# Two key tiles at a time in a cross-attention loop

## The chip, the cores and the metric

The kernel runs on one core of a Trainium2 chip. The metric is the device time of one execution in microseconds (us). The names of the engines are those of the profile: PE is TensorE (PEld its weight loads), DVE is VectorE, ACT is ScalarE, POOL is GpSimd, SP is SyncE, which here only issues DMAs.

## The reference

A gated cross-attention block is followed by a mixture of experts. The attention is the part that matters here (batch 8, 512 queries, 1024 keys, 16 heads of 64, float32):

```
x = x + tanh(g_xattn) * xattn(layernorm(x), ctx)
x = x + tanh(g_ffn) * moe(layernorm(x))          # 64 experts, 8 chosen, and a shared one

def xattn(latents, context):
    lat, ctx = layer_norm(latents), layer_norm(context)
    q = heads(lat @ Wq)
    k, v = heads(ctx @ Wkv)
    k = rope(k, cos, sin)
    a = softmax(clip(q @ k.T / 8, -11, 11))
    return (a @ v) @ Wo + bo
```

## The kernel before

The attention stage works on pairs of heads: 8 batches with 8 pairs each, 64 pairs, in a loop whose first two batches are written out and whose last six are a hardware loop. A pair takes eight steps, c = 0 to 7, one for each tile of 128 keys. In one step three pairs are in flight: the keys and queries of pair g are projected (`project`), pair g - 1 gets its scores and value products (`attend`), and pair g - 2 is divided by its softmax denominator, multiplied by Wo and added to the rows (`tail`). p is the number of the pair in its batch, m = p % 4 its place in a group of four; the values of four pairs are projected together, one tile (`value_tile`) in some of the steps.

Each engine runs its own list of instructions in order, and they meet by semaphores. In step c PE does, in this order: the scores of tile c (six matmuls, two heads side by side on 64 rows each), in some steps a value projection into `ps_v` (six matmuls on the full array), a projection of keys (steps 0 and 4) or of queries (step 2) into `ps_k`, and the product of the clipped exponentials of tile c - 2 with the values into `ps_o` (two heads side by side on 64 columns each). In step 1 comes the denominator (`s_den`) into `ps_y`, in steps 5 and 7 a half of the output product with Wo, into `ps_y` as well. The last pair of a batch also transposes the next batch's rows in steps 3 to 7.

The scores have two buffers in PSUM (`c % 2`), the exponentials `e` four in SBUF (`c % 4`). A score tile goes to ACT (exponential), to POOL (the clip, as bounds of the exponential), to DVE (running sum `e_sum`) and back to PE (value product). A half of the keys goes from `ps_k` to ACT (four copies that swap halves, `k_sw`), DVE (products with cosine and sine), POOL (sum), ACT (rounded copy, `s_khi`), DVE (the rest, `s_klo`). The queries go from `ps_k` to ACT (`s_qe`) and DVE (`s_qlo`). `ps_k`, `ps_y`, `k_c` and `k_sw` have one buffer each: `s_cos` and `s_qlo` tell PE that `ps_k` is free, `s_add` (written by `add_result` on DVE) that `ps_y` is.

DVE also carries the routing of the batch before (`route`, in steps of nearly every pair) and the layer norms of the next batch; POOL carries, in the last six batches, five indirect DMAs (`scatter`) in each of the pairs 1 to 6, in steps 0, 1, 4, 5 and 7, and two in pair 7. SP loads the weights of the next pair: `wqk` behind `s_k`, `wv` behind `s_vp`, `wo` behind `s_out`.

Of the kernel before, what the change touches and what calls it, by code (L numbers as in the profile page):

```python
# [11 lines left out]
P = 128  # L12
# [694 lines left out]
def attention(nc, pers, rope, ins, wqk_dram, wv_dram, xs_dram, slots_dram, gates_dram, router):  # L707


    with ExitStack() as ctx:  # L710
# [56 lines left out]
        OUT = {5: 0, 7: 1}  # L767
# [110 lines left out]
        def _(pe):  # L878
# [10 lines left out]

            def step(g, m, c, project, attend, b=None, p=None):  # L890
# [3 lines left out]
                if attend:  # L894
                    pe.wait_ge(s_exp, 1 + g * 8 + c)
                    if c == 0:
                        pe.wait_ge(s_qlo, 1 + g)
                        pe.wait_ge(s_klo, 1 + g * 2)
                    if c == 4:
                        pe.wait_ge(s_klo, 2 + g * 2)  # L900
                    for part, (kp, qp) in enumerate(((0, 0), (0, 1), (1, 0))):
                        for hh in range(2):
                            rows = slice(hh * DH, (hh + 1) * DH)
                            mm = pe.matmul(scores[:, c % 2, hh * N:(hh + 1) * N], k_t[rows, att, kp, c * P:(c + 1) * P],  # L904
                                           q_t[rows, att, qp, :], start=(part == 0), stop=(part == 2))
                    mm.then_inc(s_scores, 1)
# [12 lines left out]
                tile = value_tile(m, c) if project else None  # L919
                if tile is not None:  # L920
                    quad = g // 4
                    if tile == 0:
                        pe.wait_ge(wv_loaded, quad * 16 + 16)
                    if tile == 0 and p == 0:
                        pe.wait_ge(s_affine, 1 + (b + 1) * CHUNKS)
                    pe.wait_ge(s_v, 1 + quad * 8 + tile)
                    k = 0
                    for cc in range(C2):
                        for a, bb in ((0, 0), (0, 1), (1, 0)):
                            mm = pe.matmul(ps_v[:], ctx_t[:, a, cc, tile * P:(tile + 1) * P], wv[:, bb, cc],  # L930
                                           start=(k == 0), stop=(k == 5))
                            k += 1
                    mm.then_inc(s_vp, 1)

                if project and c in (0, 4):
                    half = c // 4
                    if c == 0:
                        pe.wait_ge(w_loaded[jj], (g - jj) // 2 * 16 + 16)
                    else:
                        pe.wait_ge(s_qlo, 2 + g)  # L940
                    pe.wait_ge(s_cos, 1 + g * 2 + half)
                    k = 0
                    for cc in range(C2):
                        for a, bb in ((0, 0), (0, 1), (1, 0)):
                            mm = pe.matmul(ps_k[:], wqk[:, jj, bb, cc, 1], ctx_t[:, a, cc, half * N:(half + 1) * N],  # L945
                                           start=(k == 0), stop=(k == 5))
                            k += 1
                    mm.then_inc(s_k, 1)

                if project and c == 2:  # L950
                    pe.wait_ge(s_cos, 2 + g * 2)
                    k = 0
                    for cc in range(C2):
                        for a, bb in ((0, 0), (0, 1), (1, 0)):
                            mm = pe.matmul(ps_k[:], wqk[:, jj, bb, cc, 0], lat_t[:, a, cc, :],
                                           start=(k == 0), stop=(k == 5))
                            k += 1
                    mm.then_inc(s_q, 1)

                if attend if c >= 2 else tail:  # L960
                    tile = (c + 6) % 8
                    buf = (m + 3 if c >= 2 else m + 2) % 4
                    pe.wait_ge(s_clip, 1 + g * 8 + c)
                    if c == 2:
                        pe.wait_ge(s_oraw, g + 1)
                    if m == 2 and c == 1:
                        pe.wait_ge(s_v, 1 + (g // 4 + 1) * 8)
                    for hh in range(2):
                        mm = pe.matmul(ps_o[hh * DH:(hh + 1) * DH, :], v[:, tile, buf, hh * DH:(hh + 1) * DH],  # L969
                                       e[:, tile % 4, hh * N:(hh + 1) * N], start=(tile == 0), stop=(tile == 7))  # L970
                    mm.then_inc(s_pv, 1)

                if c == 1 and tail:
# [5 lines left out]
                    mm.then_inc(s_den, 1)  # L979
# [957 lines left out]
```

## Time and profile before

| | |
|---|---|
| median of 3 runs | 2500.61 us (2500.23 to 2509.32) |
| span of the profiled execution, first to last instruction | 2497.7 us |
| PE busy | 2279.6 us (91%) |
| DVE busy | 2022.6 us (81%) |
| POOL busy | 1733.2 us (69%) |
| ACT busy | 1541.5 us (62%) |
| mean granted clock of TensorE | 0.968 of full speed |

The device time is the span and what lies around it, start and end of the program. Busy times are those of the whole run; the attention stage is one part of it (the scores run from 66.2 to 1884.5 us), and the expert stage behind it is another. A busy time counts compute instructions; the time that an engine spends on issuing a DMA is not counted, nor what it waits for a semaphore. Granted clock 1.00 is 2.4 GHz, 0.50 is 1.2 GHz.

### The profile page before, as it was taken

Reading aid. Unit: us, or ns where it says so; the run is one execution under the profiler, and the core shown is the slowest. Engines: PE = TensorE matmul, PEld = TensorE weight load, DVE = VectorE, ACT = ScalarE, POOL = GpSimd, SP = SyncE. Lnnn points to the kernel's source line nnn. Section 1 sums busy time; section 2 is a strip of 40 time slices with the busy share of each in tenths; the row PEclk is TensorE's granted clock in tenths of the full one; section 3 lists DMA queues with packets and bytes.
Section 4 is the critical chain, followed back from the end, with each engine's and each line's share of the span. In section 5 each row is a group of like instructions: output and inputs, shape, how many; then the busy total and the mean of one; then the engine's idle time right before and its main releaser. Section 6 shows DMA issues by size and latency. Waiting matters only on the chain. (4 is left out here: it accounts for less than half of the span.)

```text
span 2497.7 us, 40655 instructions
## 1 busy us (share of the span) xinstructions
PE 2279.6 (91%) x11366; PEld 1272.1 (51%) x11366; DVE 2022.6 (81%) x3507; ACT 1541.5 (62%) x2620; POOL 1733.2 (69%) x1515
## 2 busy tenths in 40 slices
PE   3999999999999999999999999999997989999990
PEld 2444445444444444454444444444443668987770
DVE  4778787988988898888889888988896757788883
ACT  4667666756676666667666766665662337766660
POOL 2777685588868886877798688868874700277776
PEclk9999999999999999999999999999998999999995
DMA  9533443111211111111111121111114447799994
GB/s 343 192 127 123 144 154 123 39 62 47 73 48 60 43 60 62 64 60 52 58 47 60 46 74 47 60 48 62 51 52 158 160 150 259 262 327 316 331 321 131
DMA packets 163057, 305.76 MB, mean 122 GB/s; under 512 B 19763, under 2 KB 99059, under 8 KB 160115
## 3 DMA queue, kind: packets, MB, share of 16 engines
q1 hardware_dynamic: 134706, 235.40, 27.6%
q0 software_dynamic: 24576, 67.14, 8.2%
q8 instruction: 105, 1.72, 0.3%
q14 instruction: 150, 1.22, 0.2%
q10 hardware_dynamic: 3520, 0.27, 0.1%
HBM read 172.99 MB, written 129.76 MB: 121 GB/s over the span
## 5 line engine op out<-in xcount | busy, mean ns | idle before, releaser
L1140 POOL TENSOR_SCALAR e<-e 128x1024 f32<-128x1024 f32 x512 | 707.7, 1382 | 319.2 <-ACT e L1048 265.9
L1048 ACT ACTIVATE e<-scores 128x1024 f32<-128x1024 f32 x512 | 525.0, 1025 | 425.9 <-PE scores L904 382.2
L1288 DVE TENSOR_TENSOR e_sum<-e_sum,e 128x1024 f32<-128x1024 f32 x384 | 590.6, 1538 | 100.6 <-POOL e L1140 100.3
L969 PE MATMUL ps_o<-e,v 128*64 128x512 f32 x2048 | 558.8, 624 | 7.9 <-POOL e L1140 7.9
L904 PE MATMUL scores<-q_t,k_t 64*128 64x512 f32 x3072 | 503.7, 433 | 15.5 <-issue 9.7
L904 PEld LDWEIGHTS scores<-q_t,k_t 64*128 64x128 f32 x3072 | 253.2, 188 | 376.4 <-issue 288.2
L1883 POOL DMA_INDIRECT more<-results_in_blocks,index x256 | 246.7, 964 | 247.3 <-DMA results_in_blocks<-more 165.5
L1066 ACT ACTIVATE k_sw<-ps_k 32x512 f32<-32x512 f32 x512 | 301.7, 589 | 53.9 <-PE ps_k L945 48.5
L1120 POOL DMA_INDIRECT rows_in_blocks<-room,r_index_now x192 | 257.4, 1340 | 48.9 <-issue 47.9
L1132 POOL TENSOR_TENSOR k_c<-k_c,k_sw 128x512 f32<-128x512 f32 x128 | 192.6, 1505 | 46.7 <-DVE k_sw L1273 43.9
L945 PE MATMUL ps_k<-ctx_t,wqk 128*128 128x512 f32 x768 | 215.2, 416 | 1.0 <-DVE ctx_t L1164 0.3
L930 PE MATMUL ps_v<-wv,ctx_t 128*128 128x512 f32 x768 | 212.7, 412 | 2.4 <-ACT v L1059 2.4
L969 PEld LDWEIGHTS ps_o<-e,v 128*64 128x64 f32 x2048 | 102.1, 135 | 190.5 <-issue 157.5
L1800 PE MATMUL ps_out<-down_all,room 128*128 (+1 forms) x640 | 194.0, 385 | 2.3 <-DVE room L1858 1.4
L930 PEld LDWEIGHTS ps_v<-wv,ctx_t 128*128 128x128 f32 x768 | 134.8, 188 | 72.2 <-issue 45.5
L945 PEld LDWEIGHTS ps_k<-ctx_t,wqk 128*128 128x128 f32 x768 | 137.3, 192 | 65.9 <-issue 39.2
L1825 DVE SCALAR_TENSOR_TENSOR x<-more,gate,x 128x256 f32<-128x256 f32 x256 | 123.1, 481 | 50.7 <-DMA more<-results_in_blocks,index 49.5
L1780 PE MATMUL ps_hid<-x_nat,room 128*128 128x128 f32 x1024 | 157.4, 276 | 1.3 <-DVE room L1854 1.2
L1005 PE MATMUL ps_y<-wo,o_n 128*128 128x256 f32 x512 | 148.3, 413 | 11.2 <-DVE x L1211 7.6
L1278 DVE TENSOR_TENSOR k_t<-k_c,k_t 128x512 fp32r<-128x512 f32 x128 | 122.6, 958 | 42.8 <-ACT k_t L1074 42.7
L1005 PEld LDWEIGHTS ps_y<-wo,o_n 128*128 128x128 f32 x512 | 89.3, 195 | 127.7 <-issue 110.3
L1757 ACT ACTIVATE x_nat<-ps_x 128x256 f32<-128x256 f32 x320 | 121.2, 379 | 49.3 <-PE ps_x L1807 45.3
(286 smaller groups left out, 3498.6 us busy)
## 6 DMA issues: line engine op xcount, KB each, us to landing
rows_in_blocks<-room SPq DMA_DIRECT2D x16, 2560.0 KB, 10.7
x_nat<-rows_in_blocks SPq DMA_DIRECT2D x160, 256.0 KB, 5.1
results_in_blocks<-more SPq DMA_DIRECT2D x80, 512.0 KB, 4.1
wqk<-wqk_pairs SPq DMA_DIRECT2D x65, 512.0 KB, 3.5
wv<-wv_quads SPq DMA_DIRECT2D x17, 1024.0 KB, 4.8
x_nat<-in_ctx SPq DMA_DIRECT2D x9, 1024.0 KB, 7.8
wo<-in_L_xattn_Wo SPq DMA_DIRECT2D x66, 128.0 KB, 3.3
down_all<-in_L_ffn_down_w SPq DMA_DIRECT2D x16, 512.0 KB, 6.1
```

Source lines behind the costliest of these rows:

```text
L904: mm = pe.matmul(scores[:, c % 2, hh * N:(hh + 1) * N], k_t[rows, att, kp, c * P:(c + 1) * P], q_t[rows, att, qp, :], start=(part == 0), s ...
L930: mm = pe.matmul(ps_v[:], ctx_t[:, a, cc, tile * P:(tile + 1) * P], wv[:, bb, cc], start=(k == 0), stop=(k == 5))
L945: mm = pe.matmul(ps_k[:], wqk[:, jj, bb, cc, 1], ctx_t[:, a, cc, half * N:(half + 1) * N], start=(k == 0), stop=(k == 5))
L969: mm = pe.matmul(ps_o[hh * DH:(hh + 1) * DH, :], v[:, tile, buf, hh * DH:(hh + 1) * DH], e[:, tile % 4, hh * N:(hh + 1) * N], start=(tile ...
L1005: mm = pe.matmul(ps_y[:, i, :], o_n[:, t * P:(t + 1) * P], wo[:, jj], start=True, stop=True)
L1048: act.activation(e[:, c % 4], scores[:, c % 2], ACT.Exp, scale=SCALE).then_inc(s_exp, 1)
L1066: st = act.activation(k_sw[to], ps_k[of], ACT.Copy)
L1120: pool.indirect_dma_start(xs_dram, bass.IndirectOffsetOnAxis(ap=router.index_now[:, t, k:k + 1], axis=0), router.rows[:, t], None).then_in ...
L1140: pool.tensor_scalar(e[:, c % 4], e[:, c % 4], EXP_HI, EXP_LO, ALU.min, ALU.max).then_inc(s_clip, 1)
L1288: dve.tensor_tensor(total, e[:, 0] if c == 2 else total, e[:, tile % 4], ALU.add).then_inc(s_sum, 1)
L1800: pe.matmul(ps_y[:, i % 4, 0:D], act_g[:, i % 4], w, start=True, stop=True).then_inc(s_dn, 1)
L1883: pool.indirect_dma_start(land[:, k], None, y_dram[0:blocks_of(b, k) * P, :], bass.IndirectOffsetOnAxis(ap=at, axis=0)).then_inc(y_in[k], 16)
```

## The change

Steps go in twos. In an even step PE does the scores of tiles c and c + 1 behind each other, into the two buffers, then the projections; in an odd step it does the value products of two tiles behind each other, those whose scores came two steps earlier. The value projection of a step stands at its end. The second half of the output product moves from step 7 to step 0 of the next pair, between the scores and the key projection; the first half moves from step 5 to step 6.

The other engines keep all their operations and take them in another order:
- ACT: the exponential stands first in its step. The four swap copies are spread: two in step 0 and two in step 1, then one in step 4, two in step 5, one in step 6. The rounded copy of the keys moves from steps 3 and 7 to step 4 and to step 0 of the next pair, the query copy from step 2 to 3.
- DVE: products with cosine and sine move from steps 1 and 5 to 2 and 7, behind the running sum; `add_result` of the first half from step 6 to the end of step 7, of the second half from step 0 to 1; the quotient from step 2 to 3, the low part of the queries from step 2 to 4, that of the keys from steps 4 and 7 to 5 and to step 1 of the next pair.
- POOL: the clip stands first; the sum of the keys moves from steps 2 and 6 to 3 and 7, the two divisions from 3 and 4 to 4 and 5.
- `s_pv` counts two tiles at a time.

The core of the diff (the bodies of the moved projections stay as they were and become functions `project_keys`, `project_queries`, `project_values`, `score_tile`):

```diff
         def value_tile(m, c):
-            if m == 0:
-                return {3: 0, 5: 1, 6: 2, 7: 3}.get(c)
-            if m == 1:
-                return {1: 4, 3: 5, 5: 6, 7: 7}.get(c)
-            return None
+            return {(0, 4): 0, (0, 6): 1, (0, 7): 2, (1, 0): 3, (1, 2): 4, (1, 4): 5, (1, 6): 6, (2, 0): 7}.get((m, c))
...
+            def weighted_values(g, m, c):
+                pe.wait_ge(s_clip, 1 + g * 8 + c)
+                if c == 3:
+                    pe.wait_ge(s_oraw, g + 1)
...
+                for tile in ((c + 5) % 8, (c + 6) % 8):
+                    for hh in range(2):
+                        mm = pe.matmul(ps_o[hh * DH:(hh + 1) * DH, :], v[:, tile, buf, hh * DH:(hh + 1) * DH],
+                                       e[:, tile % 4, hh * N:(hh + 1) * N], start=(tile == 0), stop=(tile == 7))
+                mm.then_inc(s_pv, 1)
...
+                if attend and c % 2 == 0:
+                    score_tile(g, att, c)
+                    score_tile(g, att, c + 1)
+
+                if c == 0 and exists(g - 3):
+                    pe.wait_ge(s_on, 2 + (g - 1) * 2 + 2)
+                    pe.wait_ge(s_add, 2 + (g - 1) * 2 + 1)
+                    for i in range(2):
+                        mm = pe.matmul(ps_y[:, i, :], o_n[:, (2 + i) * P:(3 + i) * P], wo[:, att], start=True, stop=True)
+                    mm.then_inc(s_out, 1)
...
                 if project and c in (0, 4):
+                    project_keys(g, jj, c // 4)
                 if project and c == 2:
+                    project_queries(g, jj)
...
+                if c == 6 and tail:
+                    pe.wait_ge(s_on, 2 + g * 2 + 1)
+                    pe.wait_ge(s_rec, g + 1)
+                    pe.wait_ge(wo_loaded[jj], (g - jj) // 2 * 16 + 16)
...
+                if c % 2 and (attend if c >= 3 else tail):
+                    weighted_values(g, m, c)
...
+            SWAP = {0: (0, 0, 1), 1: (0, 2, 3), 4: (1, 0), 5: (1, 1, 2), 6: (1, 3)}
...
+                if attend:
+                    act.wait_ge(s_scores, g * 8 + c + 1)
+                    act.wait_ge(s_pv, g * 4 + c // 2)
+                    act.wait_ge(s_sum, g * 7 + SUM_READ[c])
+                    act.activation(e[:, c % 4], scores[:, c % 2], ACT.Exp, scale=SCALE).then_inc(s_exp, 1)
+                if attend and c == 0:
+                    act.wait_ge(s_turned, 1 + g * 2)
+                    act.activation(k_t[:, 1 - jj, 0, N:S], k_c[:], ACT.Copy).then_inc(s_khi, 1)
...
+                if project and c in SWAP:
+                    swap_halves(g, c)
...
-                if project and c in (1, 5):
+                if project and c in (2, 7):
                     half = c // 4
...
+                if c == 7 and tail:
+                    add_result(g, 0)
+                if c == 3 and tail:
                     dve.wait_ge(s_seed, g + 1)
...
-                if project and c == 2:
+                if project and c == 4:
                     dve.wait_ge(s_qe, g + 1)
```

## Rows read from the trace of the kernel before

**Rows 1.** PE in order of time: start us, us, what, [idle before].

```profile
1035.43 1.65 PE L955 MATMUL ps_k<-lat_t,wqk 128*128 128x512 f32 x6
...
1060.42 1.65 PE L955 MATMUL ps_k<-lat_t,wqk 128*128 128x512 f32 x6
1062.00 1.08 PE L969 MATMUL ps_o<-e,v 128*64 128x512 f32 x4
1063.01 0.96 PE L904 MATMUL scores<-q_t,k_t 64*128 64x512 f32 x6
1063.90 1.65 PE L930 MATMUL ps_v<-wv,ctx_t 128*128 128x512 f32 x6
```

**Rows 2.** Busy time by stretch (PE, PEld, DVE, ACT, POOL; clock, DMA, GB/s), pair 3.

```profile
1035.00:1060.00 25.00, 23.78 (x118) 10.60 (x116) 22.19 (x27) 16.81 (x26) 22.86 (x19) 1.00 0.15 52
```

**Rows 3.** Groups by line, POOL: busy us, mean ns, idle before.

```profile
L1140 POOL TENSOR_SCALAR e<-e 128x1024 f32<-128x1024 f32 x512 | 707.7, 1382 | 319.2 <-ACT e L1048 265.9 <-DVE index L543 25.6
...
L1120 POOL DMA_INDIRECT rows_in_blocks<-room,r_index_now x192 | 257.4, 1340 | 48.9 <-issue 47.9 <-ACT e L1048 1.0
...
L1142 POOL TENSOR_TENSOR o_n<-o_raw,r_den 128x256 f32<-128x256 f32 x64 | 82.2, 1284 | 5.0
```

**Rows 4.** Single lines, duration in ns: shortest, median, longest.

```profile
L1140 POOL TENSOR_SCALAR e<-e x512: 1031/1361/2114, 68.5 to 1886.4; 128x1024 f32<-128x1024 f32 x171
...
L1120 POOL DMA_INDIRECT rows_in_blocks<-room,r_index_now x192: 996/1146/1948, 508.7 to 1845.4; - x192
...
L1288 DVE TENSOR_TENSOR e_sum<-e_sum,e x384: 1203/1225/2985, 79.8 to 1891.2; 128x1024 f32<-128x1024 f32 x192
```

**Rows 5.** PE in order of time, inside one score tile that starts at 903.90.

```profile
904.24 0.40 PE L904 MATMUL scores<-q_t,k_t 64*128 64x512 f32 x2
...
904.47 0.39 PE L904 MATMUL scores<-q_t,k_t 64*128 64x512 f32 x2
```

**Rows 6.** PE in order of time, two value products behind each other at the stage's end.

```profile
1888.79 1.94 PE L969 MATMUL ps_o<-e,v 128*64 128x512 f32 x8
```

**Rows 7.** PE in order of time, two projections behind each other at the stage's start.

```profile
57.61 1.53 PE L945 MATMUL ps_k<-ctx_t,wqk 128*128 128x512 f32 x6
58.98 1.52 PE L930 MATMUL ps_v<-wv,ctx_t 128*128 128x512 f32 x6
```

**Rows 8.** Groups by line, DVE and ACT: busy us, mean ns, idle before.

```profile
L1288 DVE TENSOR_TENSOR e_sum<-e_sum,e 128x1024 f32<-128x1024 f32 x384 | 590.6, 1538 | 100.6 <-POOL e L1140 100.3
...
L1048 ACT ACTIVATE e<-scores 128x1024 f32<-128x1024 f32 x512 | 525.0, 1025 | 425.9 <-PE scores L904 382.2 <-DVE e_sum L1288 35.7 <-issue 4.4
...
L1066 ACT ACTIVATE k_sw<-ps_k 32x512 f32<-32x512 f32 x512 | 301.7, 589 | 53.9 <-PE ps_k L945 48.5
...
L1273 DVE TENSOR_TENSOR k_sw<-k_sw,sin_t 128x512 f32<-128x512 f32 x128 | 101.6, 794 | 0.0
...
L1211 DVE SCALAR_TENSOR_TENSOR x<-ps_y,minus_gate,x 128x512 f32 (+1 forms) x128 | 95.2, 744 | 41.5 <-PE ps_y L1005 40.1 <-issue 0.7
...
L1272 DVE TENSOR_TENSOR k_c<-ps_k,cos_t 128x512 f32<-128x512 f32 x128 | 87.7, 685 | 35.8 <-ACT k_sw L1066 35.2
...
L1293 DVE SCALAR_TENSOR_TENSOR r_den<-o_n,r_den 128x512 f32<-128x512 f32 x64 | 54.0, 844 | 2.2
```

**Rows 9.** POOL and DVE in order of time, pair 3.

```profile
1036.96 0.29 POOL L102 TENSOR_TENSOR power<-moments,eps 128x2 f32<-128x2 f32 x1
1037.33 0.72 POOL L102 TENSOR_TENSOR power<-power,minus_half 128x2 f32<-128x2 f32 x1
...
1041.00 1.78 DVE L1288 TENSOR_TENSOR e_sum<-e_sum,e 128x1024 f32<-128x1024 f32 x1 [1.79 <-POOL e L1140]
1041.79 3.34 POOL L1140 TENSOR_SCALAR e<-e 128x1024 f32<-128x1024 f32 x2
```

**Rows 10.** PE behind a wait: in order of time, and busy time by stretch.

```profile
1017.47 1.11 PE L320 MATMUL ps_y<-ident,rows_now 128*128 128x128 f32 x4 [3.12 <-DVE rows_now L312]
...
1018.00:1022.00 4.00, 4.00 (x14) 1.31 (x12) 4.00 (x5) 1.62 (x2) 3.75 (x3) 0.50 0.00 0
```

More of the change, by code:

```diff
@@ L888, in _, with score_tile @@
                 turn_rows(n, n)
+            def score_tile(g, att, c):
+                pe.wait_ge(s_exp, 1 + g * 8 + c)
+                if c == 0:
+                    pe.wait_ge(s_qlo, 1 + g)
+                    pe.wait_ge(s_klo, 1 + g * 2)
+                if c == 4:
+                    pe.wait_ge(s_klo, 2 + g * 2)
+                for part, (kp, qp) in enumerate(((0, 0), (0, 1), (1, 0))):
+                    for hh in range(2):
+                        rows = slice(hh * DH, (hh + 1) * DH)
+                        mm = pe.matmul(scores[:, c % 2, hh * N:(hh + 1) * N], k_t[rows, att, kp, c * P:(c + 1) * P],
+                                       q_t[rows, att, qp, :], start=(part == 0), stop=(part == 2))
+                mm.then_inc(s_scores, 1)
@@ new lines, in project_keys @@
+            def project_keys(g, jj, half):
+                if half == 0:
+                    pe.wait_ge(w_loaded[jj], (g - jj) // 2 * 16 + 16)
+                else:
+                    pe.wait_ge(s_qlo, 2 + g)
+                pe.wait_ge(s_cos, 1 + g * 2 + half)
+                k = 0
+                for cc in range(C2):
+                    for a, bb in ((0, 0), (0, 1), (1, 0)):
+                        mm = pe.matmul(ps_k[:], wqk[:, jj, bb, cc, 1], ctx_t[:, a, cc, half * N:(half + 1) * N],
+                                       start=(k == 0), stop=(k == 5))
+                        k += 1
+                mm.then_inc(s_k, 1)
@@ L893, in step @@
                 tail = exists(g - 2)
[L894 to L906, printed above, removed]
+                if attend and c % 2 == 0:
[7 more added lines that the diff above has]
+                    mm.then_inc(s_out, 1)
                 chunk = chunk_at(b, p, c) if project else None
@@ L917, in step @@
                     pe.wait_ge(t_lo, b * CHUNKS + (4 if c == 0 else 6))
[L919 to L933, printed above, removed]
@@ L935, in step @@
-                if project and c in (0, 4):
[L936 to L948, printed above, removed]
@@ L950, in step @@
-                if project and c == 2:
[L951 to L971, printed above, removed]
@@ new lines, in step @@
+                if c % 2 and (attend if c >= 3 else tail):
+                    weighted_values(g, m, c)
+                if c == 1 and tail:
+                    pe.wait_ge(s_add, 2 + g * 2)
+                    pe.wait_ge(s_sum, g * 7 + 4)
+                    for hh in range(2):
+                        mm = pe.matmul(y_flat[hh * DH:(hh + 1) * DH], ones[:], e_sum[:, hh * N:(hh + 1) * N],
+                                       start=True, stop=True)
+                    mm.then_inc(s_den, 1)
@@ L1006, in step @@
+                tile = value_tile(m, c) if project else None
+                if tile is not None:
+                    project_values(g, b, p, tile)
+                if c == 7 and not attend and not project:
+                    pe.wait_ge(s_on, 2 + g * 2 + 2)
+                    pe.wait_ge(s_add, 2 + g * 2 + 1)
+                    for i in range(2):
+                        mm = pe.matmul(ps_y[:, i, :], o_n[:, (2 + i) * P:(3 + i) * P], wo[:, jj], start=True, stop=True)
                     mm.then_inc(s_out, 1)
@@ L1294, in step @@
                                              op0=ALU.subtract, op1=ALU.mult).then_inc(s_rec, 1)
-                if project and c == 2:
+                if project and c == 4:
                     dve.wait_ge(s_qe, g + 1)
```

159 lines of the change are left out of this document (82 added, 77 removed).

## The prediction

> **What bounds the kernel now.** I read the view of busy time over the whole run first, then the order in time of TensorE (PE) in the attention stage, then the groups by line, and last the order in time of GpSimd (POOL) and VectorE (DVE). The attention stage runs from 66 us to about 1,900 us, and only that stage is changed. In it PE shows one group directly behind the other: a query projection starts at 1060.42, the value product behind it at 1062.00, the scores of the next tile at 1063.01, the value projection at 1063.90 [rows 1]. So a projection of six matmuls costs PE 1.58 us, a value product 1.01 us and a score tile 0.89 us, with no wait between them. From query projection to query projection pair 3 of a batch takes 1060.42 - 1035.43 = 24.99 us [rows 1]. A pair without value projections costs about 25 us; one with four of them costs 24.99 + 4 x 1.58 = 31.3 us.
>
> PE is not alone at its limit. In the 25 us of that pair POOL is busy for 22.86 [rows 2], and ahead of each of its five scatters stand 0.27 us of issue that do not count as busy (1.34 in all for five): 24.2 of 25. So in the pairs without value projections POOL is as full as PE; in the others PE alone sets the time.
>
> **What the change gives PE.** Groups of one shape of the array come behind each other. Inside a score tile the matmul pairs follow at 904.24 and 904.47, so at 0.23 us [rows 5]; three such are 0.69, against the 0.89 of a tile that stands between other shapes. A second score tile behind the first saves 0.20, four times a pair: 0.80. Two value products behind each other take 1.94 where one alone takes 1.08, so the second adds 0.86 in place of 1.01 [rows 1, 6]: 0.15 saved, four times: 0.60. A key projection directly followed by a value projection takes 58.98 - 57.61 = 1.37 in place of 1.58 [rows 7]: 0.21 saved. Per four pairs there are 28 full-array groups (8 key, 4 query, 8 output and 8 value), and the new order makes 17 runs of them, so 11 meet a neighbour: 11 x 0.21 / 4 = 0.58 a pair. Together PE loses 0.80 + 0.60 + 0.58 = 1.98 us of work per pair, or 64 x 1.98 = 127 us. That scores behind scores gain like the others is not in the trace; its bounds are 0 and 0.20 a tile, and I take 0.20, since the other two shapes both gain.
>
> The Trainium skill (TensorEngine Tiling (Array Packing), Tiling Modes) says that changing the tiling mode drains TensorE. The trace agrees, with 1.58 against 1.37 [rows 1, 7]. By that rule alone the run would shorten by the 127 us.
>
> **What it costs: a chain.** The scores, exponentials, clips and sums keep their number, and so do the DMAs of the SyncE queue: the load of the next Wo rows now follows the second output product into step 0, and it is needed more than a pair later; the load of Wv waits for the eighth value tile one step longer, with a whole pair to go. These I cost at nothing; they would cost their landing time only if the cover of several steps were gone.
>
> But each engine works its instructions in order, and the new order puts four waits on one loop. I follow it through a plain pair (number 3) from the end of POOL's clip of tile 1 to the same clip a pair later, at the mean durations of the groups by line [rows 3, 8] and the small steps from the order in time [rows 9].
> 1. POOL has two small reciprocal steps (0.29 + 0.72, 1.08 with their gaps), a scatter (0.27 + 1.34) and the clip of tile 2 (1.38): 4.07.
> 2. DVE adds tile 2 (1.54), makes the quotient in two steps (0.69 + 0.84), adds tile 3 (1.54) and only then, in step 4, makes the low part of the queries (0.69): 5.30, so 9.37. For the two passes that read 128x512 out of PSUM I take the 0.69 of the cosine product, which does too.
> 3. PE may overwrite `ps_k` only now: the second key projection waits there, since PE is ready at 6.92 (cosine product done at 1.89, query projection 1.58, two value products 1.87, two score tiles 1.58). It takes 1.65 to its last result: 11.02.
> 4. ScalarE (ACT) has put the exponential of tile 5 behind the first copy of that projection: 0.59 + 1.03 = 1.62, so 12.64.
> 5. POOL clips tile 5 (1.38), finishes the division (1.28), scatters (1.61) and clips tile 6 (1.38): 5.65, so 18.29.
> 6. DVE adds tile 6 (1.54), multiplies by cosine and sine (0.69 + 0.79), and only then adds the first half of the output to the rows (0.74): 3.76, so 22.05.
> 7. PE's second output product, moved behind the first two score tiles of the next pair, overwrites `ps_y` and waits for that; behind it on PE stands the first key projection. 0.86 (it streams as many columns as a value product behind another) + 1.65 = 2.51, so 24.56.
> 8. ACT has put the exponential of tile 1 behind two copies of that projection: 1.18 + 1.03 = 2.21, so 26.77.
> 9. POOL clips tile 1 (1.38): 28.15 us.
>
> So a plain pair takes 28.1 where it took 24.99: +3.1. PE's own work in it is less than before by 1.98, so PE waits for at least 5 us, in three places: for the low queries, for the cosine product that frees `ps_k` for the query projection, and longest for the added output. There PE has done, from 11.02, two value products (1.87), two score tiles (0.89 + 0.69), an output product (1.01), two value products and two score tiles, 11.02 + 7.91 = 18.93, and waits until 22.05: 3.1 us. With the shortest clip, scatter and sum of the run (1.03, 1.00, 1.20) [rows 4] and 0.69 for each pass of DVE over 128x512 the steps are 3.38, 4.47, 1.65, 1.62, 4.61, 3.32, 2.51, 2.21 and 1.03: 24.8 us. These are the two ends. I take the upper, since in the chain DVE's sums run beside POOL's clips, as at 1041.00: a sum took 1.78 there, and two clips 3.34 [rows 9].
>
> The Trainium skill (SBUF — State Buffer, SBUF: two separate sides) says that a DVE instruction with two SBUF inputs and a GpSimd instruction that reads SBUF exclude each other. The trace agrees in direction, with 1.78 against a shortest sum of 1.20 [rows 4, 9].
>
> Value projections add to the loop, because ACT copies each one out ahead of the next exponential. In step 0 (tile 3 of the second pair of four, tile 7 of the third) the copy ends 1.38 + 0.60 after the key projection, 0.80 later than the two swap copies do. In step 4 (first and second pair) it is 1.38 + 0.60 (as a swap copy, over as many columns) - 0.59 = 1.39. In step 2 (second pair) the third exponential waits for the query projection, the value tile and its copy: 1.89 (a sum of 1.20 and the cosine product) + 1.48 + 1.65 + 0.59 + 1.03 + 0.59 for the pass that the quotient needs = 7.23 after the clip, where step 2 of the chain needs it at 5.61: 1.62. So the four kinds of pair take 28.15 + 1.39 = 29.5, 28.15 + 0.80 + 1.62 + 1.39 = 32.0, 28.9 and 28.1, against 31.3, 31.3, 25.0 and 25.0 before: -1.8, +0.7, +3.9 and +3.1, or +5.9 per four pairs and +11.8 per batch. At 24.8 for a plain pair it is -7.4 per four pairs and -14.8 per batch, and POOL's 24.2 us would not allow much less. The pairs with routing work keep their extra cost in my sum: their additional DVE work falls on the chain now, and fell on waits of PE before, as the 3.12 us at 1017.47 shows [rows 10].
>
> Scatters run in the last six of the eight batches; there I count 6 x 11.8 = 71 us. In the first two the loop is shorter by the two scatters (3.2 a pair), so I count no change there. The profiled run spans 2497.7 us; 2.9 us lie around it against the median of 2500.61. 2497.7 + 71 + 2.9 gives 2572, and I say 2570.
>
> **Rivals.** (a) Faster: the chain closes at its shorter durations, and PE's saving shows. It decides at a plain pair of 26.6 us: 4 x 26.6 plus the 6.0 of value copies is what four pairs took before, 112.6. For it speaks that the median sum takes 1.23 and not 1.54, and the median scatter 1.15 and not 1.34 [rows 4]: that takes 3 x 0.31 + 2 x 0.19 = 1.3 off the chain, to 26.8, close to that point. POOL's 24.2 us keep the pairs without value tiles where they are, so of the 127 us only the half in the other pairs is to be had: about 64, and 2435.
> (b) Slower, and the clock falls too: the wait for the added output is 3.1 us in my sum, and after the 3.12 us wait at 1017.47 PE ran at a granted clock of 0.50 from 1018 to 1022 [rows 10], the lower of its two levels (1.2 GHz). If each plain pair lost some 2 us in this way behind its wait, 4 x 2 x 6 = 48 us more: 2620.
> (c) No change: chain and saving cancel, with a plain pair near 26.6: 2500.
> (d) The order is new but scores behind scores gain nothing: 4 x 0.20 x 64 = 51 us less on PE's side. On the chain this changes nothing, so it lies inside the forecast.
>
> **Chances.** My forecast (slower by the chain) 0.41, (b) 0.18, (a) 0.29, (c) 0.12. About 0.5% (12.5 us) is what a measurement of this kernel can tell from no change. So faster 0.29, same 0.12, slower 0.59. The range reaches from 2435, the rival that is faster, to 2660, which is (b) with the first two batches losing 5 us each as well and a plain pair 0.7 longer: 2435 to 2660. The slower cases by themselves lie between 2520 and 2660.
>
> **What would show it.** Right: PE now waits for DVE's `x` addition (largest wait), for `q_t` and for `k_c`; value products at 1.87 for two and scores at 1.59 for two; ACT waits for `ps_k` ahead of the second exponential; plain pairs near 28 us and pairs with four value tiles near 31. Wrong: PE stays without gaps and a plain pair takes 25 us or less; or DVE's sums fall to 1.2 us throughout, because they no longer meet the clips; or the largest wait stands on another path, such as the denominator or the routing.

## The result, and the profile after

The changed kernel takes 2791.94 us (median; 2789.74 to 2793.70) where the kernel before takes 2502.03 beside it: a ratio of 1.1145, with a 95% interval of 1.1124 to 1.1165. It is slower, as forecast, but by 290 us where 70 were forecast, and outside the range.

The busy times and the granted clock of the changed kernel, from the page of its profile (span 2788.8 us):

```profile
PE 2265.1 (81%) x11366; PEld 1405.0 (50%) x11366; DVE 1949.9 (70%) x3507; ACT 1527.1 (55%) x2620; POOL 1706.1 (61%) x1515
...
PEclk9999989998989998989988998999899899999995
```

PE, DVE, ACT and POOL are each busy for less time than before. PE was busy for 2279.6 us and is for 2265.1, so it stands idle for 306 us more, a little over the 291 us by which the span is longer. The engine that was busy for 91% of the span, with gaps of 1.2 us in the 25 of a plain pair [rows 2], is now busy for 81%. The waits of PE say where (total, times, longest, in us):

```profile
PE ps_k L908 <- DVE q_t L1325: 210.1, 62, 5.1
PE ps_k L918 <- DVE k_c L1313: 54.2, 59, 4.7
PE ps_y L963 <- DVE x L1239: 45.9, 41, 4.7
```

Before, the largest such row came to 22.2 us in all, and none was for the low queries. Now the key projection waits in 62 of 64 pairs for the low part of the queries, 3.4 us on average. Pair by pair, from one query projection to the next, in the fifth batch (length; busy time of PE, PEld, DVE, ACT, POOL; then the granted clock), pairs 2 to 7:

```profile
1144.42:1178.23 33.81, 25.34 (x115) 13.92 (x115) 23.70 (x30) 17.27 (x26) 26.24 (x25) 0.85 0.15 52
1178.23:1208.85 30.62, 24.42 (x114) 12.84 (x114) 20.46 (x26) 17.28 (x28) 24.18 (x20) 0.89 0.12 43
1208.85:1247.78 38.93, 33.09 (x150) 20.49 (x151) 24.21 (x39) 20.33 (x29) 23.64 (x22) 0.87 0.11 38
1247.78:1281.69 33.91, 28.68 (x135) 16.67 (x135) 25.36 (x49) 17.87 (x26) 23.02 (x20) 0.95 0.16 56
1281.69:1309.90 28.21, 23.59 (x126) 13.20 (x126) 21.60 (x28) 17.48 (x27) 23.97 (x18) 1.00 0.17 60
1309.90:1349.41 39.51, 29.78 (x135) 15.61 (x135) 27.13 (x31) 24.00 (x35) 14.61 (x13) 0.83 0.15 49
```

and pairs 4 and 5 in the kernel before, which have value projections and in which PE had no gap:

```profile
1060.42:1093.23 32.81, 32.81 (x158) 17.35 (x156) 25.76 (x37) 22.17 (x30) 26.14 (x23) 1.00 0.13 45
1093.23:1120.99 27.76, 27.76 (x131) 13.40 (x129) 26.33 (x49) 17.81 (x25) 22.02 (x18) 1.00 0.24 86
```

Pair 3 took 24.99 before at a clock of 1.00 [rows 1, 2]; it takes 30.62 at 0.89. Pairs 4 and 5 are longer by 6.1 us each. The eight pairs add up to 272.5 us where they were 232.3. What happens in pair 3 is seen on PE, in order of time:

```profile
1179.79 1.94 PE L947 MATMUL ps_o<-e,v 128*64 128x512 f32 x8
1181.66 1.67 PE L895 MATMUL scores<-q_t,k_t 64*128 64x512 f32 x12
1187.25 2.93 PE L908 MATMUL ps_k<-ctx_t,wqk 128*128 128x512 f32 x6 [3.92 <-DVE q_t L1325]
1189.98 1.06 PE L320 MATMUL ps_y<-ident,rows_now 128*128 128x128 f32 x4
1190.96 2.71 PE L947 MATMUL ps_o<-e,v 128*64 128x512 f32 x8
```

on ACT and DVE in the same stretch:

```profile
1180.06 0.62 ACT L1082 ACTIVATE q_t<-ps_k 128x512 fp32r<-128x512 f32 x1
...
1180.86 2.07 DVE L1307 TENSOR_TENSOR e_sum<-e_sum,e 128x1024 f32<-128x1024 f32 x1 [2.09 <-POOL e L1160]
1182.86 0.68 DVE L1319 TENSOR_TENSOR o_n<-ps_y,r_den 128x512 f32<-128x512 f32 x1
1183.57 1.05 DVE L1321 SCALAR_TENSOR_TENSOR r_den<-o_n,r_den 128x512 f32<-128x512 f32 x1
1184.55 2.05 DVE L1307 TENSOR_TENSOR e_sum<-e_sum,e 128x1024 f32<-128x1024 f32 x1
1186.52 0.68 DVE L1325 TENSOR_TENSOR q_t<-ps_k,q_t 128x512 fp32r<-128x512 f32 x1
```

ACT has copied the queries at 1180.68. All that then keeps PE from the key projection is a subtraction of 0.68 us, and it starts 5.84 us later, since DVE stands at the sum of tile 2, the quotient and the sum of tile 3 first. PE is free at 1183.3 and waits 3.92 us. Behind the wait the clock is at the lower of its levels for a while (granted 0.50 over the key projection, 0.70 over the value products): the projection takes 2.93 where it takes 1.65, two value products 2.71 where they take 1.94 [rows 1, 6].

What the change was to give PE is there: two value products take 1.94 and start 1.87 ahead of the next group, as summed, and two score tiles take 1.67. That PE is busy for only 14.5 us less all the same is put down to the half clock behind the waits: in the kernel below with most of the waits mended (all four edits) PE is busy for 95.5 us less than here, with as many matmuls.

### The profile page after: what moved, and what is told of

Its sections match the earlier page's. It is cut to its first block and busy times, and to the rows that moved or that the text cites. A ratio compares the mean times of both kernels' runs of the same rounds, so it can differ in the third digit from the quotient of the medians.

```text
span 2788.8 us, 40713 instructions
## 1 busy us (share of the span) xinstructions
PE 2265.1 (81%) x11366; PEld 1405.0 (50%) x11366; DVE 1949.9 (70%) x3507; ACT 1527.1 (55%) x2620; POOL 1706.1 (61%) x1515
## 5 line engine op out<-in xcount | busy, mean ns | idle before, releaser
L1160 POOL TENSOR_SCALAR e<-e 128x1024 f32<-128x1024 f32 x512 | 641.7, 1253 | 623.6 <-ACT e L1067 588.7
L947 PE MATMUL ps_o<-e,v 128*64 128x512 f32 x2048 | 517.1, 627 | 13.7 <-ACT v L1102 12.7
L908 PE MATMUL ps_k<-ctx_t,wqk 128*128 128x512 f32 x768 | 273.0, 502 | 213.6 <-DVE q_t L1325 210.1
L895 PE MATMUL scores<-q_t,k_t 64*128 64x512 f32 x3072 | 431.8, 413 | 8.4 <-issue 7.7
L1148 POOL DMA_INDIRECT rows_in_blocks<-room,r_index_now x192 | 297.4, 1549 | 40.2 <-issue 39.2
L908 PEld LDWEIGHTS ps_k<-ctx_t,wqk 128*128 128x128 f32 x768 | 171.5, 232 | 275.4 <-DVE q_t L1325 235.3
L933 PEld LDWEIGHTS ps_v<-wv,ctx_t 128*128 128x128 f32 x768 | 164.4, 217 | 51.8 <-issue 11.7
L1102 ACT ACTIVATE v<-ps_v 128x512 f32<-128x512 f32 x128 | 76.6, 598 | 181.4 <-PE ps_v L933 181.2
L1307 DVE TENSOR_TENSOR e_sum<-e 128x1024 f32<-128x1024 f32 x64 | 78.5, 1227 | 108.4 <-POOL e L1160 81.4
L918 PE MATMUL ps_k<-lat_t,wqk 128*128 128x512 f32 x384 | 109.3, 421 | 54.2 <-DVE k_c L1313 54.2
```

Source lines behind the costliest of these rows:

```text
L1148: pool.indirect_dma_start(xs_dram, bass.IndirectOffsetOnAxis(ap=router.index_now[:, t, k:k + 1], axis=0), router.rows[:, t], None).then_in ...
L1160: pool.tensor_scalar(e[:, c % 4], e[:, c % 4], EXP_HI, EXP_LO, ALU.min, ALU.max).then_inc(s_clip, 1)
L1307: dve.tensor_tensor(e_sum[:], e[:, 0] if c == 2 else e_sum[:], e[:, tile % 4], ALU.add).then_inc(s_sum, 1)
```

## The experiments

My theory (A) was that the time goes into the order on DVE: the low queries come too late, PE waits for them and then runs at half clock. Against it stood that the order on ACT, with each odd exponential behind copies, is what makes the loop long (B), and that filling two score buffers together is the cost itself (C). Each time is a median, with its ratio to the kernel before, measured beside it; PE's busy time and the clock are those of the profiled run:

| kernel | us | ratio, 95% interval | PE busy | clock |
|---|---|---|---|---|
| low queries at the head of step 4 | 2641.66 | 1.0567 (1.0540 to 1.0594) | 2196.8 | 0.956 |
| low queries at the head of step 3 | 2632.09 | 1.0519 (1.0501 to 1.0537) | 2211.8 | 0.947 |
| exponentials in pairs | 2723.20 | 1.0881 (1.0856 to 1.0906) | 2228.6 | 0.942 |
| cosine and sine first | 2777.92 | 1.1107 (1.1088 to 1.1126) | 2244.3 | 0.927 |
| low queries (step 3), addition first | 2630.60 | 1.0508 (1.0478 to 1.0537) | 2219.6 | 0.950 |
| and exponentials in pairs | 2594.66 | 1.0360 (1.0336 to 1.0383) | 2212.0 | 0.952 |
| and cosine and sine first (all four) | 2507.20 | 1.0016 (1.0004 to 1.0027) | 2169.6 | 0.967 |
| filler ahead of the wait | 2756.50 | 1.1016 (1.0988 to 1.1045) | 2285.7 | 0.947 |
| scores one tile a step again | 2860.83 | 1.1434 (1.1415 to 1.1453) | 2308.2 | 0.929 |
| before, value products paired | 2491.70 | 0.9947 (0.9929 to 0.9965) | 2232.7 | 0.969 |
| before, scores and value products paired | 2492.51 | 0.9956 (0.9941 to 0.9971) | 2188.5 | 0.964 |
| before, low queries late | 2906.00 | 1.1623 (1.1598 to 1.1648) | 2376.6 | 0.915 |

**The low queries earlier.** Two places, ahead of the sum of tile 3 (step 4) or of that of tile 2 and the quotient (step 3, shown; the other has `c == 4` there):

```
+                if project and c == 3:
+                    dve.wait_ge(s_qe, g + 1)
+                    dve.tensor_tensor(q_t[:, jj, 1], ps_k[:], f32(q_t[:, jj, 0]), ALU.subtract).then_inc(s_qlo, 1)
                 if (attend and c >= 2) or (tail and c == 0):
                     tile = (c + 7) % 8
...
-                if project and c == 4:
-                    dve.wait_ge(s_qe, g + 1)
-                    dve.tensor_tensor(q_t[:, jj, 1], ps_k[:], f32(q_t[:, jj, 0]), ALU.subtract).then_inc(s_qlo, 1)
```

> The changed kernel with one edit: VectorE makes the low part of the queries at the head of its step 4, ahead of the running sum of tile 3 that stood before it there. Theory A (the key projection in step 4 waits for VectorE's low queries, 210 us over 62 waits in the row of waits, and the half clock behind those waits doubles the price): the sum that is passed takes 1.20 to 2.30 us, so the waits shrink to 100 us or so and 100 to 150 us come back, 2640 to 2690 us. Rival B (ScalarE's order, odd exponentials behind the copies out of the projections, is what makes the loop long): the wait at the key projection gets shorter and the same time is lost behind the exponential of tile 5, 2740 to 2790 us. Rival C (filling two score buffers together is the limit): no change above 0.5%, 2778 us or more.

> The changed kernel with one edit: the low part of the queries is made at the head of VectorE's step 3, ahead of the running sum of tile 2 and of the two operations of the quotient, as soon as ScalarE's copy of the queries is there. Theory A: in pair 3 of the profile the copy was there 2 us ahead of PE's being free for the key projection, so the wait goes to under 50 us in all, the half clock behind it goes with it, and 170 to 250 us come back, 2540 to 2620 us. Rival B: the sums, the quotient and with it the clips of tiles 4 and 5 come 0.7 us later, and what was lost at the key projection is lost behind the exponential of tile 5, 2700 to 2790 us. Rival C: 2778 us or more.

150 us come back in step 4 and 160 in step 3: the first as theory A said, the second less than it said (170 to 250). With the edit in step 3, pair 3 on DVE:

```profile
1105.95 0.69 DVE L1303 TENSOR_TENSOR q_t<-ps_k,q_t 128x512 fp32r<-128x512 f32 x1 [1.80 <-ACT q_t L1082]
1106.56 1.77 DVE L1310 TENSOR_TENSOR e_sum<-e_sum,e 128x1024 f32<-128x1024 f32 x1
```

and on PE, where nothing waits:

```profile
1107.08 1.65 PE L895 MATMUL scores<-q_t,k_t 64*128 64x512 f32 x12
1108.66 1.66 PE L908 MATMUL ps_k<-ctx_t,wqk 128*128 128x512 f32 x6
```

In the waits of PE that kernel has no row for the low queries any more; another has grown from 45.9 to 134.9:

```profile
PE ps_y L963 <- DVE x L1239: 134.9, 49, 4.7
```

That is the wait at the added output, which the prediction had as the largest. It was second in line: as long as PE was held at the key projection, it came to the output product late enough.

**The other places in the order.** Exponentials in pairs put the odd one directly behind the even one on ACT; cosine and sine first puts both products ahead of the running sum in steps 2 and 7; addition first puts `add_result(g, 0)` at the head of DVE's step 7.

```
-                if attend:
-                    act.wait_ge(s_scores, g * 8 + c + 1)
...
+                if attend and c % 2 == 0:
+                    for t in (c, c + 1):
+                        act.wait_ge(s_scores, g * 8 + t + 1)
...
+                if c == 7 and tail:
+                    add_result(g, 0)
                 if c == 1 and exists(g - 3):
                     add_result(g - 1, 1)
...
+                if project and c in (2, 7):
+                    half = c // 4
...
                 if (attend and c >= 2) or (tail and c == 0):
                     tile = (c + 7) % 8
```

> The changed kernel with one edit: on ScalarE the exponential of an odd tile stands directly behind that of the even tile before it, ahead of the copies of keys, queries and values, as the two score buffers are filled behind each other. Theory A: the clips and sums come a little earlier, but the low queries stay behind the sum of tile 3 and the quotient; 0 to 60 us come back, 2730 to 2792 us. Rival B (the odd exponentials, held behind four part copies of the projection, starve GpSimd and VectorE): 100 to 200 us come back, 2590 to 2690 us. Rival C: 2778 us or more.

> The changed kernel with one edit: VectorE multiplies the projected keys with cosine and sine ahead of the running sum in steps 2 and 7, and the low queries stay where the change put them. In the run with all edits this one gave 87 us where 20 to 50 were expected. Theory A (VectorE's order is the cost, and the late low queries are its largest item): alone it gives less than it did on top of the others, 30 to 90 us, 2700 to 2760 us, and the wait at the key projection stays above 150 us. Rival A2 (the sums ahead of cosine and sine are the root, and the low queries only where it shows): 120 us or more, under 2670 us, and the wait at the key projection shrinks under 120 us.

> On top of the early low queries (step 3): VectorE adds the first half of the output at the head of its step 7, ahead of the running sum of tile 6, the product with the cosine and that with the sine. In the run with the early low queries the waits at the key projection were gone and 134.9 us over 49 waits stood at the second half of the output, which needs this addition. Theory A (VectorE's order, one late item after the other): 60 to 130 us come back against 2632 us, 2500 to 2570 us. Rival B (ScalarE's exponentials are late anyway): under 40 us come back, 2590 to 2630 us. Rival C (a floor of the doubled steps): 2590 us or more and the wait moves to the next thing of the loop.

> The early low queries and the early addition, and with them ScalarE's exponentials two behind each other (which alone gave 69 us to the changed kernel). Theory A: the exponentials are worth little once VectorE's order is mended, 10 to 40 us below the run without them. Rival B: 60 to 100 us below it. Either way: below the kernel before (2504 us) only if the merging's 127 us less PE work come out; my estimate 2470 to 2540 us. Rival C: 2560 us or more.

> As the last, and VectorE multiplies the projected keys with the cosine and the sine ahead of the running sum in steps 2 and 7, so that the query projection (50 us of waits) starts earlier and the wait behind it with the turned keys too. Theory A: another 20 to 50 us, 2440 to 2510 us. Rival: the sums that come 1.5 us later hold up the denominator and the clips' buffers, no gain or up to 40 us lost.

Alone, the exponentials give 69 us, a little over theory A's range and under B's, and cosine and sine 14, less than either theory said; the wait for the low queries even grew, to 257.6. On top of the low queries the addition gives nothing (2632 to 2631), as B and C had it and A not. Its wait did fall, from 134.9 to 27.1, but most of that went into two others (the first had 49.7 before):

```profile
PE ps_k L918 <- DVE k_c L1318: 89.8, 61, 4.7
PE ps_k L908 <- DVE k_c L1318: 30.2, 30, 2.2
```

Both are waits for the cosine product. The exponentials give another 36 us there, as A had it, but the time stays above the 2470 to 2540 us that I had estimated, where C had its floor; with cosine and sine first the two waits fall to 15.5 us and to nothing, 87 us go with them where 20 to 50 were expected, and the floor was none. So the gains don't add: what an edit is worth depends on which wait of the loop ends last. All four together give 285 of the 290 us. B was a smaller part of the cause, not a wrong one.

**The doubling by itself.** Two kernels take it apart from the order: the changed one with scores one tile a step again (its edit is shown), and the kernel before with scores and value products paired on PE (value tile 0 moves behind the products in its step), and every other engine as it was. A third pairs the value products alone.

```
-                if attend and c % 2 == 0:
+                if attend:
                     score_tile(g, att, c)
-                    score_tile(g, att, c + 1)
```

> The changed kernel with the doubling of the scores alone undone: one tile of scores in each step, as in the kernel before; the order of every other engine, the paired value products and the moved projections stay as the change put them. Theory A (the order of VectorE and ScalarE costs, not the doubling): the wait at the key projection stays above 150 us and the time stays at 2740 us or more. Rival C (two score buffers filled together are the cost): 2500 to 2640 us.

> The kernel before with the doubling on PE alone: scores of two tiles behind each other in the even steps, value products of two tiles in the odd ones; the projections, the output projection and every other engine's order stay as before. Theory A (the change's new order on VectorE and ScalarE lost the time, not the doubling): 2440 to 2520 us. Rival C (filling two score buffers together holds PE, whatever the others' order): 2550 us or more.

> The kernel before with one part of the change: the value products of two key tiles behind each other, in the odd steps (the projection of value tile 0 stands behind them in its step). Scores stay one tile a step and every other engine's order is that of before. Theory A (merging saves PE 0.15 us a change of form, and this part needs nothing from DVE's order): 4 x 0.15 x 64 = 38 us less PE time, of which what is on the path comes off, 2465 to 2500 us. Rival B (each even tile's product comes a step later, so the step that gets two of them waits or the odd steps are too full): 2510 to 2540 us. That the part does nothing on the path: 2490 to 2512 us.

Undoing the doubling of the scores makes the changed kernel slower by 69 us, and the wait for the low queries stays (205.5 us in 62 times): C falls. In the old order the doubling gains 0.44% (0.29 to 0.59). The value products alone gain as much (0.53%, at the edge of what can be told from no change); pairing the scores as well adds nothing to it that can be measured, though it takes another 44 us off PE's busy time.

**The late low queries alone**, in the kernel before (`if project and c == 2` becomes `c == 4`):

> The kernel before with one edit: the low queries are made at the end of VectorE's step 4, behind the running sum of tile 3, where the change puts them, and no longer in step 2. Theory A (that place alone costs the larger part of the loss): PE gets waits of 2 us or more at the key projection in nearly every pair, 100 to 200 us and the half clock with them, 2580 to 2700 us. Rival (it costs only in the change's steps, where PE comes to the key projection earlier): 2500 to 2550 us.

404 us are lost, over twice what was expected and more than by the whole change. The row of PE's waits for it, and one of the longest in order of time:

```profile
PE ps_k L945 <- DVE q_t L1297: 355.8, 62, 10.3
```

```profile
1213.43 0.97 PE L904 MATMUL scores<-q_t,k_t 64*128 64x512 f32 x6
1224.69 2.93 PE L945 MATMUL ps_k<-ctx_t,wqk 128*128 128x512 f32 x6 [10.29 <-DVE q_t L1297]
1227.54 1.31 PE L969 MATMUL ps_o<-e,v 128*64 128x512 f32 x4
```

So this one place suffices for a loss of that size. In the change's order mending it gives 160 us: what it costs depends on what stands around it.

**The half clock.** Eight matmuls of a key projection's shape into the free `ps_v`, ahead of the wait, in 32 of 64 pairs; nothing reads them:

```
+                    if g_p in (2, 3, 4, 6):
+                        for k in range(8):
+                            pe.matmul(ps_v[:], wqk[:, jj, 0, 0, 1], ctx_t[:, 0, 0, N:S], start=True, stop=True)
                     pe.wait_ge(s_qlo, 2 + g)
```

> The changed kernel itself, and TensorE does useless work where it waits for the low queries: eight matmuls of the key projection's shape into the value projection's buffer, ahead of the wait, in the four of eight pairs in which that buffer is free there (pairs 2, 3, 4 and 6 of each batch, 32 in all; nothing reads the product). The wait stays; what changes is that the engine isn't idle in most of it. If the half clock behind the wait is part of the price: in pair 3 the key projection took 2.93 us behind it instead of 1.66, the value products 2.71 instead of 1.94, 2 us together; in 32 pairs 20 to 65 us come back, 2725 to 2770 us. If the wait alone is the price (what is slow behind it is hidden by the other engines): 2780 to 2800 us; if the useless work is itself in the way: above 2800 us.

```profile
1167.20 2.11 PE L905 MATMUL ps_v<-ctx_t,wqk 128*128 128x512 f32 x8
1171.19 1.66 PE L911 MATMUL ps_k<-ctx_t,wqk 128*128 128x512 f32 x6 [1.89 <-DVE q_t L1328]
1173.22 1.94 PE L950 MATMUL ps_o<-e,v 128*64 128x512 f32 x8
```

That is pair 3 again: the low queries come no earlier, but PE has idled for 1.89 us in place of 3.92, the projection takes 1.66 and not 2.93, the value products 1.94 and not 2.71. 35 us come back in all, as expected where the half clock is part of the price. They don't come from pair 3, though. Pairs 3 and 4 with the filler:

```profile
1162.15:1193.50 31.35, 25.61 (x123) 14.09 (x123) 21.10 (x26) 17.03 (x27) 23.62 (x20) 0.95 0.13 42
1193.50:1228.38 34.88, 31.07 (x159) 18.64 (x159) 24.22 (x39) 20.50 (x29) 23.65 (x22) 1.00 0.12 42
```

Pair 4, where a routing product and a value projection stand behind the key projection, falls from 38.93 to 34.88, so by 4.05 us. That is about what its three groups behind the wait were longer by at half clock: the key projection 1.27 (2.93 to 1.66), the routing product 1.62 (3.51 to 1.89), the value projection 1.27 (2.91 to 1.64). It comes out like that in five of the eight batches, and pair 4 gives 26 us over all eight. Pair 3 takes 31.35 where it took 30.62: the 2.0 us that its two groups gain are lost again at the added output, for which PE now waits 2.60 us and not 0.85:

```profile
1183.87 2.04 PE L966 MATMUL ps_y<-wo,o_n 128*128 128x256 f32 x4 [2.60 <-DVE x L1242]
```

So the half clock is part of the price, but what a pair pays for it depends on the waits that come after.

**Where PE's saving stays.** With all four edits PE has 110 us less work than before, and the time is that of before. To see whether DVE sets the pace, six of its seven running sums in each pair were cut to half their width, in that kernel and in the kernel before (they leave out part of the denominators of every second head):

```
+                    w = 2 * N if c == 2 else N
+                    dve.tensor_tensor(e_sum[:, 0:w], e[:, 0, 0:w] if c == 2 else e_sum[:, 0:w], e[:, tile % 4, 0:w],
+                                      ALU.add).then_inc(s_sum, 1)
```

> The kernel with the four edits (2507 us), and VectorE's running sums after the first cover only the first 512 of 1024 columns, so that the denominators of every second head are of two tiles only; six of seven sums of each pair take about half as long, some 4.5 us less on VectorE a pair. Theory D (with the order mended VectorE's own work sets the pace, so PE's saved time is not seen): 100 to 250 us come off, 2260 to 2400 us. Rival E (PE and its clock, or GpSimd, set it): less than 60 us, 2450 to 2507 us.

> The kernel before with the same cut of the running sums. Theory D (before, PE's own 2280 us of work and VectorE's pace lay close together, PE ahead): 20 to 80 us come off and PE's busy share goes up, 2420 to 2480 us, so much less than in the kernel with the four edits. Rival E: as much comes off here as there.

With all four edits 2396.91 us (ratio 0.9585, 0.9566 to 0.9604), so 110 less; before 2470.40 (0.9877, 0.9858 to 0.9897), so 31 less. The page's busy times, first of the one, then of the other:

```profile
PE 2137.2 (89%) x11366; PEld 1327.5 (55%) x11366; DVE 1769.2 (74%) x3507; ACT 1518.2 (63%) x2620; POOL 1559.3 (65%) x1515
```

```profile
PE 2271.8 (92%) x11366; PEld 1273.2 (52%) x11366; DVE 1788.4 (73%) x3507; ACT 1536.3 (62%) x2620; POOL 1555.7 (63%) x1515
```

The sizes are at the lower end of theory D's, and the difference between the two is as it said: less work on DVE is worth over three times as much in the mended order with PE's groups paired. With DVE relieved that order is 73 us faster than the order before. The cut relieves POOL too (1740.0 to 1559.3 us busy in the mended order, and its clips take 1.13 us on average and not 1.25), so DVE and POOL as a pair is what is shown, not DVE alone.

**Two more repairs**, on top of all four: the second addition ahead of the sum of tile 7, and with it the key projection of step 0 ahead of the second output product.

```
-                if c == 1 and exists(g - 3):
+                if c == 0 and exists(g - 3):
                     add_result(g - 1, 1)
```

> All four edits (low queries, first addition, exponentials, cosine and sine; 2507 us), and the addition of the second half of the output at the head of VectorE's step 0, ahead of the running sum of tile 7, where it stood behind it at the head of step 1: PE's largest wait was there, 53.5 us over 30 waits, at the denominator. Theory A: 15 to 45 us come off, 2460 to 2492 us. Rival C (a floor of the doubled steps near the time before): 2495 to 2520 us, the wait goes elsewhere.

> As the last, and PE projects the keys of step 0 ahead of the second half of the output (which waited 17.5 us over 18 waits for the first half's addition). Theory A: another 5 to 20 us. Rival: the second addition comes 1.7 us later and the denominator waits again; 0 to 30 us lost.

2509.72 us (1.0034, 1.0017 to 1.0051) and 2540.47 (1.0152, 1.0135 to 1.0169): no gain, and a loss of 31. The first is what rival C said there, a floor near the time before; the half sums point to DVE and POOL for it. The loss has about the size that its rival gave, but not the place: the query and key projections wait for the cosine product (34.3 and 25.6 us), more than the denominator for its sum (21.1).

## Why the prediction was right in sign and wrong in size

- **PE's saving** held. Its first two terms, 0.80 + 0.60 us a pair, are 90 us; the kernel before with both paired is busy for 91.1 us less (2279.6 - 2188.5). Value products alone were put at 38 and gave 46.9; so scores gain too, and rival (d) is out. The Trainium skill (TensorEngine Tiling (Array Packing), Tiling Modes) says that changing the tiling mode drains TensorE. The traces agree, at about 0.14 us a change (last section). By that rule alone the run would have been shorter by all of the saving; PE's work was, the time was not. With all four edits, where the third term (projections in runs) is in as well, it is 110.0 of 127, at nearly the clock of before (0.967 and 0.968).
- **The chain** was the right mechanism: the low queries in step 4 hold `ps_k`. Where the clock stayed at 1.00 the predicted loop has nearly the right length, 28.21 us in pair 6, against 28.9 for its kind. That is in part luck: PE waits 2.35 us there at the low queries, close to the 2.45 summed, but 0.85 at the added output, not 3.1; and the pair took 26.12 before, not 25.0.
- **The step that failed** is the third of the chain with what hangs on it: PE waits for the low queries from 6.92 to 9.37, so 2.45 us, and the longest wait stands at the added output, 3.1 us. Measured it is 3.4 us on average and up to 5.1 at the low queries, and 1.1 (45.9 in 41) at the added output. In pair 3 the two sums in front of the low queries take 2.07 and 2.05, where the mean of 1.54 was used although one beside a clip had shown 1.78 [rows 9]: 1.0 of the 1.5 us by which the wait of that pair is longer than summed. Over all pairs these two take 1.45 and 1.94 on average, only 0.3 more than summed. In pair 2, where the wait is 5.1, 2.47 us of row work (`rows_now`) stand on DVE ahead of the second sum. The rest was not taken apart.
- **The pairs with value projections** are where that step cost most. The sum let PE's value projections run beside the chain and charged only their copies, so that pairs 0, 1, 4 and 5 of a batch came out 2.2 us shorter together than before. Measured in the fifth batch they are 21.1 us longer (140.3 against 119.3): PE had no gap in them, and now waits 2.9 to 4.0 us in each at the low queries alone. The other four were put at 14.0 us longer and are 19.1. So a batch is longer by 40.2 and not 11.8. Part of that are prices of before: a pair with value projections was put at 31.3 and a plain one at 25.0, and measured they are 27.8 to 32.8 and 25.0 to 31.6 (pairs 2 and 7 carry row work too).
- **The half clock** was a rival, at 0.18, and put behind the added output. It came behind the low queries instead, and the likeliest case had none of it. Where the filler took it away, in 32 pairs, 35 us came back, 26 of them in pair 4 and next to none in pairs 3 and 6.
- **The batches without scatters** were counted at nothing. From the first query projection to that of the third batch they took 428.9 us before and take 478.4: the low queries are late there too, and 50 of the 290 us come from there. The other 170 of the 220 that the forecast lacked are, as an estimate, six times the 28.4 us by which the fifth batch was put too low.
- **Small things in the sum:** PE's readiness at 6.92 rests on the shortest sum (1.20) while the chain takes the mean (1.54), which makes its wait 0.3 longer than like with like; and the 1.48 in the pair with a value tile in step 2 is in no row.
- **Rival (a)**, faster, rested on the saving on PE showing in the pairs with value tiles. In the old order it does, but with 9 to 12 us and not 64. That DVE and POOL come next there is argued from the half sums, which were run in the mended order with the pairing and in the old one without it.

How the loss splits among causes is settled only as far as edits go: 160 us for the low queries alone, 285 for four places. Single shares don't add up, and the half clock's share in the pairs that weren't filled wasn't measured. Why the pairs with value projections are longer than their chain was not settled by an edit of its own.

## What to carry to other kernels

Before an engine's groups are rearranged to save it time, list for each group it issues earlier the one instruction elsewhere that frees its buffer, and move that instruction too: here a subtraction of 0.68 us behind two sums cost 160 us, in the old order 404. A wait in a loop that closes over four engines moves when it is mended, so price the orders together, not one after another. Price a wait separately in the steps where the engine that waits had no gap: there it adds to the work, and does not run beside it. And look at the second engine before counting a gain: with PE at 91% and DVE at 81% of the span, 91 us less work on PE was worth 9.

## What the runs showed of the hardware

What TensorE's clock does behind an idle stretch was sharper than I had it from one row [rows 10]: in the changed kernel the key projections behind waits of 2.3 to 2.4 us took 1.64 to 1.66 us (6 of 6, granted clock 1.00), those behind 3.9 us 2.93 in 11 of 12 (0.50). But it isn't the wait's length alone: behind 1.9 us they took from 1.66 to 2.68 (6), behind 2.9 from 1.65 to 2.87 (10), and behind 4.1 three of ten took 1.98 to 2.00.

A change of the array's shape on PE has one price here. Counted in the traces, PE goes from one shape (64\*128, 128\*64, 128\*128) to another 1525 times in the kernel before, 1198 times with the value products paired and 884 times with the scores paired too; its busy time falls by 46.9 and 91.1 us, so by about 0.14 us for each change that is gone, in both.

DVE's sums and POOL's clips changed places in length, with the same operations in another order. Before, the median clip took 1.36 us and the median sum 1.23 [rows 4]; in the changed order it is the sum that is long (shortest, median, longest in ns):

```profile
L1307 DVE TENSOR_TENSOR e_sum<-e_sum,e x384: 1207/1737/2309, 80.8 to 2178.6; 128x1024 f32<-128x1024 f32 x192
L1160 POOL TENSOR_SCALAR e<-e x512: 1029/1044/2130, 70.4 to 2175.1; 128x1024 f32<-128x1024 f32 x171
```
